# Query tiles projected in pairs of 256 columns, and early output pieces of 256 columns, in the segments without a turn

## The chip, the cores and the metric

The kernel runs on all 8 NeuronCores of one Trainium2 chip, one program for every core, each with half of one batch's queries. The metric is the device time in microseconds of the slowest core.

## The reference

A small language-model tower: token embedding with sparse additions, grouped attention (32 query heads, 8 key heads, head size 16), and a feed-forward part with ternary weights and 8-bit activations. Only the attention's projections matter here.

```python
W_eff = W.at[token_indices].add(delta);  h = W_eff[x]              # x: 4 x 1024 ids, 512 columns
n = layernorm(h)
q = (n @ Wq).reshape(b, s, 32, 16)                                 # Wq: 512 x 512
k = (n @ Wk).reshape(b, s, 8, 16);  v = (n @ Wv).reshape(b, s, 8, 16)
attn = softmax(q @ k^T * 16 ** -0.5) @ v
h = h + attn @ Wo                                                  # Wo: 512 x 512
h = h + bitlinear(layer_norm(gelu(silu(bitlinear(h, w1, b1)))), w2, b2)
```

## The kernel before

A core owns 512 queries (four tiles of 128 tokens) against the 1024 keys of its batch. The attention is a hand-ordered software pipeline over 16 segments, `SEGMENTS` (key group g, half of the queries), eight steps each: 128 steps k, preceded by a lead of 13 steps (`LEAD`) with negative k. n = k + 13 counts from the lead's start. The same loop is written out once for each engine (lines 603, 779, 933 and 1190).

In step k PE does, in this order: the two halves of unit k + 13 (raw scores of 128 queries against 1024 keys, line 1135, into PSUM banks 0 to 3 in pairs), two score items (line 1151), whatever `BESIDE` puts in the step, the weighing of step k - 2 (line 1167), and, two steps behind every second segment (k = 18, 34, 50 and so on), the turn of the outputs (line 1179). DVE reduces each unit to its row maxima (line 735); a unit's bank pair is free for the unit two further on when the reduction has read it (line 1126). After the eighth unit of a segment DVE forms the maxima's rows (lines 744 to 749), SP sends them through DRAM (lines 469 and 476), and the scores of that segment wait for them (line 1145). ACT takes the exponentials of the scores (line 897), copies a segment's outputs (line 903) and sums absolute weights (line 921, at the steps of `ABS_STEPS`). After a turn DVE takes reciprocals and multiplies (lines 757 and 759).

Score items, turns and the pieces of `BESIDE` share three PSUM banks in rotation (`S2_BANKS`); a use waits for the reader of the use three before (`free_bank`, line 981).

The pieces of `BESIDE` are what the change touches. `QK_PARTS` lists the projected parts: a key half each for 0 and 3, and query parts (m, a), 128 output rows by one tile of 128 tokens. Parts 4 to 7 are early: PE projects (line 1007, four f32 matmuls over the contraction, which the profile shows as eight records), ACT writes the high f16 part (line 859), and in the next step DVE, ahead of its reduction, writes the low part (line 711). Parts from `LATE_QUERIES` on: ACT copies to one of two buffers in `select` (line 910), and POOL splits into high and low (lines 566 and 568). SP then stores and loads a pair of tiles at fixed segments (`store_part`, `load_part`). `query` parts stand at n = 0, 1, 3, 5 and at k = 2, 10, 18, ... 74. The early output pieces (`project_early`, line 1050) project one tile's attention onto 128 of 512 columns at k = 86, 90, 94, 98, 101, 105, 109, 113; DVE adds each to the residual in the next step (line 768).

Of the kernel before, what the change touches and what calls it, by code (L numbers as in the profile page):

```python
# [15 lines left out]
F32 = mybir.dt.float32  # L16
# [4 lines left out]
ALU = mybir.AluOpType  # L21
# [153 lines left out]
def attention_semaphores(nc, stack):  # L175
    def sem(name):
# [74 lines left out]


QK_PARTS = [("k", 0, 0), ("q", 0, 0), ("q", 0, 1), ("k", 1, 0)] + \
           [("q", m, half * HT + a) for half in range(QH) for m in range(QM) for a in range(HT) if (half, m) != (0, 0)]
FIRST_KEYS, FIRST_QUERIES, LAST_KEYS = 0, (1, 2), 3
FIRST_PARTS = 4
LATE_QUERIES = 8

SELECTIONS, NEXT_KEYS = 2 + TILE_HEADS, 1 + TILE_HEADS
PLACED_GROUPS = 2  # L260
# [1 line left out]

BESIDE = [(-1, "values", 0), (0, "query", 4), (1, "query", 5), (2, "keys", 0), (3, "query", 6), (4, "keys", 1),
          (5, "query", 7), (6, "values", 1), (7, "values", 2), (9, "values", 3), (10, "values", 4), (12, "values", 5),
          (13, "values", 6), (14, "values", 7)] + \
         [(LEAD + 2 + 8 * (i - LATE_QUERIES), "query", i) for i in range(LATE_QUERIES, len(QK_PARTS))] + \
         [(LEAD + 78 + 4 * i, "turned", i) for i in range(HT)] + [(LEAD + 86 + 4 * i - i // 4, "out", i) for i in range(HT * DC)]


def beside_at(n):

    return [(kind, which) for step, kind, which in BESIDE if step == n]


def query_half(i):

    _, m, a = QK_PARTS[i]
    return m, a // HT  # L280
# [6 lines left out]
def core_programs(nc, S, F, M, A, ffn):  # L287
# [3 lines left out]
    with ExitStack() as ctx:  # L291
# [93 lines left out]
            return (x_own, x_other)[t // OT][:, :, t % OT * P:(t % OT + 1) * P]  # L385

        def beside_bank(kind, which):
            return banks[:, S2_BANKS[use_at[kind, which] % len(S2_BANKS)], 0:BANK if kind in ("keys", "turned") else P]

        def part_of(i):  # L390

            kind, n, a = QK_PARTS[i]
            if kind == "k":
                return k_parts[:, :, n * BANK:(n + 1) * BANK], ps_k[:, n, :]
            to = q_parts[:, :, n, a * P:(a + 1) * P]
            return to, ps_q[:, a * P:(a + 1) * P] if i in FIRST_QUERIES else beside_bank("query", i)

        def late_query(i):

            return select[:, i % 2].rearrange("p s n -> p (s n)").bitcast(F32)  # L400

        def part_scale(i):
            return scale[:, 0:1] if QK_PARTS[i][0] == "q" else scale[:, 1:2]
# [30 lines left out]
        def _(sp):  # L434
# [43 lines left out]
            def store_part(n):  # L478

                m, half = n % QM, n // QM  # L480
                sp.wait_ge(S.qk_lo, (FIRST_PARTS + HT * n) if n else max(FIRST_QUERIES) + 1)
# [43 lines left out]
        def _(pool):  # L525
# [36 lines left out]
            def split_query(i):  # L562

                parts, _ = part_of(i)
                pool.wait_ge(S.q_copied, i - LATE_QUERIES + 1)
                pool.tensor_copy(parts[:, 0], late_query(i)).then_inc(S.qk_split, 1)
                pool.wait_ge(S.qk_split, i - LATE_QUERIES + 1)
                pool.tensor_tensor(parts[:, 1], late_query(i), parts[:, 0], ALU.subtract).then_inc(S.qk_lo, 1)

            for t in range(TB):  # L570

# [61 lines left out]
        def _(dve):  # L633
# [128 lines left out]

            def early_residual(i):

                t, n = divmod(i, DC)
                to = M.h[:, t, n * P:(n + 1) * P]
# [44 lines left out]
        def _(act):  # L811
# [143 lines left out]
        def _(pe):  # L955
# [497 lines left out]
def first_vector_stages(dve, S, M, mark, link):  # L1453
# [302 lines left out]
```

## Time and profile before

| | us |
|---|---|
| three runs | 317.63, 318.49, 319.3; median 318.49 |
| the profiled execution | 315.18 |
| its slowest core's span (core 6) | 313.3 |
| spans of the eight cores | 307.9 to 313.3 |
| busy: PE, DVE, ACT, POOL | 278.7, 260.8, 243.2, 109.8 |

The profile is of one execution, on its slowest core. The page gives busy time by engine, slices of the span, and groups of instructions by line. The timeline lists instructions in order of time: start, duration, engine, line, operation, tiles and shape, count, and in brackets the engine's idle time ahead of it with what ended that. Where a row merges several instructions, its duration runs from the first one's start to the last one's end. Ends of matmuls are modelled; the distances between their starts are measured.

### The profile page before, as it was taken

Reading aid. Unit: us, or ns where it says so; the run is one execution under the profiler, and the core shown is the slowest. Engines: PE = TensorE matmul, PEld = TensorE weight load, DVE = VectorE, ACT = ScalarE, POOL = GpSimd, SP = SyncE. Lnnn points to the kernel's source line nnn. Section 1 sums busy time; section 2 is a strip of 40 time slices with the busy share of each in tenths; the row PEclk is TensorE's granted clock in tenths of the full one; section 3 lists DMA queues with packets and bytes.
Section 4 is the critical chain, followed back from the end, with each engine's and each line's share of the span. In section 5 each row is a group of like instructions: output and inputs, shape, how many; then the busy total and the mean of one; then the engine's idle time right before and its main releaser. Section 6 shows DMA issues by size and latency. Waiting matters only on the chain.

```text
span 313.3 us, 6173 instructions; the slowest of 8 cores (307.9 to 313.3 us)
## 1 busy us (share of the span) xinstructions
PE 278.7 (89%) x2251; PEld 126.1 (40%) x2258; DVE 260.8 (83%) x389; ACT 243.2 (78%) x452; POOL 109.8 (35%) x176
## 2 busy tenths in 40 slices
PE   4669899999999999999999999999998973785985
PEld 4258745633333333433233344343235431244542
DVE  2664388988999999999998899888885799999690
ACT  2357547588999899999999996787886997997352
POOL 6747400011010533468850003440540475334110
PEclk9979999999999999999999999999999999697899
DMA  3994737253311331233143302010150000000001
GB/s 99 133 135 147 269 103 168 60 150 94 95 38 60 94 90 33 71 94 121 58 150 94 87 10 69 5 35 2 36 236 0 1 1 0 2 0 0 33 37 66
DMA packets 15158, 23.31 MB, mean 74 GB/s; under 512 B 3384, under 2 KB 10392, under 8 KB 14872
## 3 DMA queue, kind: packets, MB, share of 16 engines
q0 software_dynamic: 3600, 12.85, 15.9%
q1 hardware_dynamic: 11528, 10.07, 11.1%
q8 instruction: 18, 0.29, 0.4%
q14 instruction: 12, 0.10, 0.1%
HBM read 19.50 MB, written 3.34 MB: 73 GB/s over the span
## 4 chain that ended last, share of the span: by engine, by line
PE 57%; DVE 22%; DMA 6%; issue 6%; ACT 5%; POOL 2%; SPq 0%; ACTq 0%; DVEq 0%; POOLq 0%
PE banks L1167 18%; PE banks L1135 18%; PE banks L1007 4%; DVE unit_max L735 4%; DMA h<-in_W,idx 3%; PE banks L1050 3%; DVE work L1572 2%; DVE work L1562 2%; DVE f_ymx L1578 2%; PE banks L1151 2%; DMA max_dram<-max_turned 2%; PE banks L1658 2%; DVE work L1493 2%; ACT probs L897 2%; PE banks L1023 2%
## 5 line engine op out<-in xcount | busy, mean ns | idle before, releaser
L735 DVE TENSOR_REDUCE unit_max<-banks 128x1 f32<-128x1024 f32 x128 | 148.4, 1214 | 9.9 <-PE banks L1135 9.1
L897 ACT ACTIVATE probs<-banks 128x512 f32<-128x512 f32 x256 | 138.1, 603 | 15.5 <-PE banks L1151 13.5
L1167 PE MATMUL banks<-probs,v 128*32 128x256 f32 x1024 | 81.6, 391 | 0.7 <-ACT o L903 0.5
L1151 PE MATMUL banks<-q,k 50*128 50x512 f16 x256 | 76.9, 382 | 2.4 <-DMA q<-max_dram 1.0
L1135 PE MATMUL banks<-k,q 48*128 48x512 f16 x256 | 77.2, 381 | 0.6 <-DVE k L412 0.2
L1167 PEld LDWEIGHTS banks<-probs,v 128*32 128x32 f32 x1024 | 20.3, 108 | 42.8 <-ACT probs L897 27.9
L1135 PEld LDWEIGHTS banks<-k,q 48*128 48x128 f16 x256 | 14.7, 94 | 48.3 <-DVE unit_max L735 31.5
L1151 PEld LDWEIGHTS banks<-q,k 50*128 50x128 f16 x256 | 17.3, 93 | 12.1 <-ACT probs L897 4.3
L1409 PE MATMUL banks<-w1q,xq_t 128*128 128x512 bf16 x62 | 16.4, 418 | 4.2 <-ACT xq_t L1423 4.1
L1007 PE MATMUL banks<-x_own_t,wq_sb 128*128 128x128 f32 x128 | 18.3, 286 | 0.0
L1007 PEld LDWEIGHTS banks<-x_own_t,wq_sb 128*128 128x128 f32 x128 | 15.5, 191 | 5.8 <-ACT probs L897 3.7
L623 POOL TENSOR_SCALAR work<-work,w_scale 128x1024 f32<-128x1024 f32 x8 | 8.9, 1116 | 25.0 <-PE banks L1151 13.4
L1629 ACT ACTIVATE k<-banks,minus_round 128x1024 bf16<-128x1024 f32 x8 | 8.9, 1108 | 11.2 <-PE banks L1650 11.2
L921 ACT ACTIVATE junk<-work 128x1024 bf16<-128x1024 f32 x16 | 17.2, 1074 | 0.0
L559 POOL DMA_DIRECT2D work<-in_w1t x8 | 4.5, 569 | 35.0 <-DMA q<-max_dram 32.2
L1658 PE MATMUL banks<-w2q,k 128*128 128x512 bf16 x62 | 15.8, 400 | 1.1 <-ACT k L1629 0.7
L1650 PE MATMUL banks<-ident,work 128*128 128x128 f32 x64 | 10.0, 312 | 5.0 <-DVE work L1590 5.0
L1493 DVE SCALAR_TENSOR_TENSOR work<-banks,c_a,b_sb 128x512 f32<-128x512 f32 x16 | 11.4, 744 | 2.4 <-PE banks L1409 2.2
L559 POOL DMA_DIRECT2D work<-in_w2t x8 | 6.2, 769 | 16.5 <-DMA q<-max_dram 16.5
L1409 PEld LDWEIGHTS banks<-w1q,xq_t 128*128 128x128 bf16 x64 | 6.6, 105 | 12.5 <-ACT xq_t L1423 4.6
L1650 PEld LDWEIGHTS banks<-ident,work 128*128 128x128 f32 x64 | 8.5, 162 | 7.4 <-issue 6.8
L1432 POOL TENSOR_SCALAR c_veps<-f_mv 128x1 f32<-128x1 f32 x4 | 1.3, 319 | 26.6 <-DVE f_mv L1466 26.6
(185 smaller groups left out, 430.0 us busy)
## 6 DMA issues: line engine op xcount, KB each, us to landing
work<-in_w1t POOLq DMA_DIRECT2D x8, 512.0 KB, 6.3
work<-in_w2t POOLq DMA_DIRECT2D x8, 512.0 KB, 5.3
q_dram<-w2q SPq DMA_DIRECT2D x24, 64.0 KB
q<-q_dram SPq DMA_DIRECT2D x14, 96.0 KB
k<-k_dram SPq DMA_DIRECT2D x4, 288.0 KB, 5.9
wo_sb<-in_wo POOLq DMA_DIRECT2D x2, 512.0 KB, 4.8
b_sb<-in_b POOLq DMA_DIRECT2D x2, 512.0 KB, 4.9
ln_g_sb<-in_ln_g SPq DMA_DIRECT2D x1, 1024.0 KB, 4.9
```

What stands on the lines that cost most here:

```text
L559: pool.dma_start(dst if w == 0 else dst.rearrange("p (c n) -> p c n", c=rows), src).then_inc(S.ffn_w[w][n], 16)
L735: dve.tensor_reduce(unit_max[:, s % 2, c:c + 1], banks[:, bank:bank + 2, :], AXY, ALU.max).then_inc(S.s1_read, 1)
L897: act.activation(probs[:, k % SLOTS, x], score_bank(use_at["item", k, x]), ACT.Exp).then_inc(S.exp, 1)
L921: act.activation(abs_junk, chunk[piece], ACT.Abs, accum_out=abs_part[:, w, c:c + 1]).then_inc(S.abs, 1)
L1007: last = pe.matmul(out, wq[:, c, m * P:(m + 1) * P], x_tile(a)[:, c], start=(c == 0), stop=(c == DC - 1))
L1135: last = pe.matmul(banks[:, S1_BANKS[n % 2] + half, :], q6[rows, queries, g * TILE_HEADS + j, a * P:(a + 1) * P], k6[rows, g, half * BANK: ...
L1151: pe.matmul(score_bank(use), k6[rows, g, kt * P:(kt + 1) * P], q6[rows, half, g * TILE_HEADS:(g + 1) * TILE_HEADS, :], start=True, stop=Tr ...
L1167: last = pe.matmul(banks[j * VW:(j + 1) * VW, PV_BANK, 0:HQ], v[:, kt, g, :], probs[:, k % SLOTS, x, jt, :], start=(kt == 0), stop=(kt == ...
L1409: last = pe.matmul(out, M.xq_t[:, t, c * P:(c + 1) * P], M.w1q[:, c, chunk(n)], start=(c == 0), stop=(c == DC - 1))
L1493: dve.scalar_tensor_tensor(out=M.u[:, t, chunk(c)], in0=bank_of_use(M, ("u", t, c)), scalar=col(M.a1, t), in1=M.b1[:, chunk(c)], op0=ALU.m ...
L1650: last = pe.transpose(out[:, c * P:(c + 1) * P], u[:, t, ic * P:(ic + 1) * P], M.ident[:])
L1658: last = pe.matmul(out, yq_t[:, t, c * P:(c + 1) * P], M.w2q[:, c, :], start=(c == 0), stop=(c == IC - 1))
```

## The change

Query parts from index 4 on become pairs of token tiles, 256 columns in one piece: two early ones (n = 0 and 3) instead of four, and five late ones (k = 10, 26, 42, 58, 74) instead of ten. The late buffer holds 256 columns and is single. The output pieces are 256 columns wide, four (k = 86, 94, 101, 109) instead of eight. ACT's, DVE's and POOL's instructions on them double in columns and halve in number.

```diff
 QK_PARTS = [("k", 0, 0), ("q", 0, 0), ("q", 0, 1), ("k", 1, 0)] + \
-           [("q", m, half * HT + a) for half in range(QH) for m in range(QM) for a in range(HT) if (half, m) != (0, 0)]
+           [("q", m, half * HT) for half in range(QH) for m in range(QM) if (half, m) != (0, 0)]
-LATE_QUERIES = 8
+LATE_QUERIES = 6
+OUT_PIECES = 2
-BESIDE = [(-1, "values", 0), (0, "query", 4), (1, "query", 5), (2, "keys", 0), (3, "query", 6), (4, "keys", 1),
-          (5, "query", 7), (6, "values", 1), (7, "values", 2), (9, "values", 3), (10, "values", 4), (12, "values", 5),
+BESIDE = [(-1, "values", 0), (0, "query", 4), (2, "keys", 0), (3, "query", 5), (4, "keys", 1), (6, "values", 1), (7, "values", 2), (9, "values", 3), (10, "values", 4), (12, "values", 5),
           (13, "values", 6), (14, "values", 7)] + \
-         [(LEAD + 2 + 8 * (i - LATE_QUERIES), "query", i) for i in range(LATE_QUERIES, len(QK_PARTS))] + \
-         [(LEAD + 78 + 4 * i, "turned", i) for i in range(HT)] + [(LEAD + 86 + 4 * i - i // 4, "out", i) for i in range(HT * DC)]
+         [(LEAD + 10 + 16 * (i - LATE_QUERIES), "query", i) for i in range(LATE_QUERIES, len(QK_PARTS))] + \
+         [(LEAD + 78 + 4 * i, "turned", i) for i in range(HT)] + [(LEAD + 86 + 8 * i - i // 2, "out", i) for i in range(HT * OUT_PIECES)]
...
+        def tokens_of(i):
+            a = QK_PARTS[i][2]
+            return slice(a * P, (a + (1 if i in FIRST_QUERIES else HT)) * P)
...
-        def late_query(i):
-            return select[:, i % 2].rearrange("p s n -> p (s n)").bitcast(F32)
+        def late_query():
+            return select[:, 0:2].rearrange("p i s n -> p (i s n)").bitcast(F32)
...
-                if i >= LATE_QUERIES + 2:
-                    act.wait_ge(S.qk_lo, i - 1)
-                act.activation(late_query(i), beside_bank("query", i), ACT.Copy,
+                if i > LATE_QUERIES:
+                    act.wait_ge(S.qk_lo, i)
+                act.activation(late_query(), beside_bank("query", i), ACT.Copy,
...
                 for c in range(DC):
-                    last = pe.matmul(out, wq[:, c, m * P:(m + 1) * P], x_tile(a)[:, c], start=(c == 0),
+                    last = pe.matmul(out, wq[:, c, m * P:(m + 1) * P], x_own[:, c, tokens_of(i)], start=(c == 0),
...
-                t, n = divmod(i, DC)
+                t, n = divmod(i, OUT_PIECES)
-                    last = pe.matmul(beside_bank("out", i), M.at_t[:, t, c * P:(c + 1) * P], M.wo[:, c, n * P:(n + 1) * P],
+                    last = pe.matmul(beside_bank("out", i), M.at_t[:, t, c * P:(c + 1) * P], M.wo[:, c, out_columns(n)],
```

## Rows read from the trace of the kernel before

**Rows 1.** The page: busy time by engine, and the granted PE clock in 40 slices.

```profile
PE 278.7 (89%) x2251; PEld 126.1 (40%) x2258; DVE 260.8 (83%) x389; ACT 243.2 (78%) x452; POOL 109.8 (35%) x176
...
PEclk9979999999999999999999999999999999697899
```

**Rows 2.** Timeline of PE, steps 42 to 44 (start, duration, instruction, count).

```profile
116.44 0.39 PE L1135 MATMUL banks<-k,q 48*128 48x512 f16 x1
...
116.98 1.16 PE L1007 MATMUL banks<-x_own_t,wq_sb 128*128 128x128 f32 x8
...
118.64 0.39 PE L1135 MATMUL banks<-k,q 48*128 48x512 f16 x1
...
119.74 0.39 PE L1135 MATMUL banks<-k,q 48*128 48x512 f16 x1
```

**Rows 3.** Timeline of DVE, steps 19 to 26 and 42 to 43.

```profile
88.27 9.13 DVE L735 TENSOR_REDUCE unit_max<-banks 128x1 f32<-128x1024 f32 x8
...
118.60 0.17 DVE L744 TENSOR_SCALAR max_parts<-unit_max 128x8 f16<-128x8 f32 x1
...
119.28 1.23 DVE L735 TENSOR_REDUCE unit_max<-banks 128x1 f32<-128x1024 f32 x1
```

**Rows 4.** Timeline of PE, two trains of f32 matmuls, of 128 and 512 columns.

```profile
85.83 0.61 PE L1007 MATMUL banks<-x_own_t,wq_sb 128*128 128x128 f32 x4
...
241.12 3.60 PE L1392 MATMUL banks<-wo_sb,x_own_t 128*128 128x512 f32 x8
```

**Rows 5.** Timeline of DVE behind the turns of steps 18, 34, 50, 66.

```profile
87.64 0.26 DVE L757 RECIPROCAL rec<-banks 128x16 f32<-128x16 f32 x1 [0.34 <-PE banks L1179]
...
109.43 2.35 DVE L735 TENSOR_REDUCE unit_max<-banks 128x1 f32<-128x1024 f32 x2
...
129.27 0.26 DVE L757 RECIPROCAL rec<-banks 128x16 f32<-128x16 f32 x1 [0.20 <-PE banks L1179]
...
129.90 3.47 DVE L735 TENSOR_REDUCE unit_max<-banks 128x1 f32<-128x1024 f32 x3
...
150.93 2.35 DVE L735 TENSOR_REDUCE unit_max<-banks 128x1 f32<-128x1024 f32 x2
```

**Rows 6.** Timeline of PE, where steps 26, 58 and 69 start.

```profile
95.34 0.39 PE L1135 MATMUL banks<-k,q 48*128 48x512 f16 x1
...
137.01 0.39 PE L1135 MATMUL banks<-k,q 48*128 48x512 f16 x1
...
152.20 0.39 PE L1135 MATMUL banks<-k,q 48*128 48x512 f16 x1
```

**Rows 7.** Timeline of ACT, behind the absolute sum of step 90.

```profile
183.51 0.23 ACT L921 ACTIVATION_READ_ACCUMULATOR junk<-work 128x1 f32 x1
```

**Rows 8.** Timeline of PE in the lead: the piece at n = 0, and unit 7.

```profile
42.03 1.16 PE L1007 MATMUL banks<-x_own_t,wq_sb 128*128 128x128 f32 x8
...
51.89 0.60 PE L1135 MATMUL banks<-k,q 48*128 48x512 f16 x2
```

**Rows 9.** Timeline of DVE in the lead, n = 1.

```profile
43.63 0.35 DVE L711 SCALAR_TENSOR_TENSOR w2q<-banks,scale,w2q 128x128 f16<-128x128 f32 x1 [0.26 <-ACT w2q L859]
43.90 1.22 DVE L735 TENSOR_REDUCE unit_max<-banks 128x1 f32<-128x1024 f32 x1
```

**Rows 10.** Timeline of PE at step 8, the wait for the second segment's maxima.

```profile
71.85 0.39 PE L1151 MATMUL banks<-q,k 50*128 50x512 f16 x1 [0.63 <-DMA q<-max_dram]
```

**Rows 11.** Timeline of PE, steps 99, 101 and 114.

```profile
196.20 0.39 PE L1151 MATMUL banks<-q,k 50*128 50x512 f16 x1 [0.47 <-DVE h L768]
...
198.19 0.39 PE L1135 MATMUL banks<-k,q 48*128 48x512 f16 x1
...
217.30 0.39 PE L1135 MATMUL banks<-k,q 48*128 48x512 f16 x1
```

**Rows 12.** Timeline of DVE behind the turn of step 98.

```profile
195.23 0.26 DVE L757 RECIPROCAL rec<-banks 128x16 f32<-128x16 f32 x1 [0.30 <-PE banks L1179]
...
196.06 1.21 DVE L735 TENSOR_REDUCE unit_max<-banks 128x1 f32<-128x1024 f32 x1
```

More of the change, by code:

```diff
@@ L261 @@
 WEIGHTS_AFTER, SQUARES_AFTER, SQUARES_AT = 5, 4, TB - 1
-BESIDE = [(-1, "values", 0), (0, "query", 4), (1, "query", 5), (2, "keys", 0), (3, "query", 6), (4, "keys", 1),
-          (5, "query", 7), (6, "values", 1), (7, "values", 2), (9, "values", 3), (10, "values", 4), (12, "values", 5),
+BESIDE = [(-1, "values", 0), (0, "query", 4), (2, "keys", 0), (3, "query", 5), (4, "keys", 1), (6, "values", 1), (7, "values", 2), (9, "values", 3), (10, "values", 4), (12, "values", 5),
           (13, "values", 6), (14, "values", 7)] + \
-         [(LEAD + 2 + 8 * (i - LATE_QUERIES), "query", i) for i in range(LATE_QUERIES, len(QK_PARTS))] + \
-         [(LEAD + 78 + 4 * i, "turned", i) for i in range(HT)] + [(LEAD + 86 + 4 * i - i // 4, "out", i) for i in range(HT * DC)]
+         [(LEAD + 10 + 16 * (i - LATE_QUERIES), "query", i) for i in range(LATE_QUERIES, len(QK_PARTS))] + \
+         [(LEAD + 78 + 4 * i, "turned", i) for i in range(HT)] + [(LEAD + 86 + 8 * i - i // 2, "out", i) for i in range(HT * OUT_PIECES)]
 def beside_at(n):
     return [(kind, which) for step, kind, which in BESIDE if step == n]
-def query_half(i):
-    _, m, a = QK_PARTS[i]
-    return m, a // HT
 WARM_UP = 8
@@ L387, in beside_bank, with out_columns @@
         def beside_bank(kind, which):
-            return banks[:, S2_BANKS[use_at[kind, which] % len(S2_BANKS)], 0:BANK if kind in ("keys", "turned") else P]
+            columns = {"keys": BANK, "turned": BANK, "query": HQ, "values": P, "out": D // OUT_PIECES}[kind]
+            return banks[:, S2_BANKS[use_at[kind, which] % len(S2_BANKS)], 0:columns]
+        def tokens_of(i):
+            a = QK_PARTS[i][2]
+            return slice(a * P, (a + (1 if i in FIRST_QUERIES else HT)) * P)
+        def out_columns(n):
+            return slice(n * D // OUT_PIECES, (n + 1) * D // OUT_PIECES)
         def part_of(i):
@@ L394, in part_of @@
                 return k_parts[:, :, n * BANK:(n + 1) * BANK], ps_k[:, n, :]
-            to = q_parts[:, :, n, a * P:(a + 1) * P]
+            to = q_parts[:, :, n, tokens_of(i)]
             return to, ps_q[:, a * P:(a + 1) * P] if i in FIRST_QUERIES else beside_bank("query", i)
-        def late_query(i):
-            return select[:, i % 2].rearrange("p s n -> p (s n)").bitcast(F32)
+        def late_query():
+            return select[:, 0:2].rearrange("p i s n -> p (i s n)").bitcast(F32)
         def part_scale(i):
@@ L480, in store_part @@
                 m, half = n % QM, n // QM
-                sp.wait_ge(S.qk_lo, (FIRST_PARTS + HT * n) if n else max(FIRST_QUERIES) + 1)
+                sp.wait_ge(S.qk_lo, (FIRST_PARTS + n) if n else max(FIRST_QUERIES) + 1)
                 for i in range(3):
@@ L565, in split_query @@
                 pool.wait_ge(S.q_copied, i - LATE_QUERIES + 1)
-                pool.tensor_copy(parts[:, 0], late_query(i)).then_inc(S.qk_split, 1)
+                pool.tensor_copy(parts[:, 0], late_query()).then_inc(S.qk_split, 1)
                 pool.wait_ge(S.qk_split, i - LATE_QUERIES + 1)
-                pool.tensor_tensor(parts[:, 1], late_query(i), parts[:, 0], ALU.subtract).then_inc(S.qk_lo, 1)
+                pool.tensor_tensor(parts[:, 1], late_query(), parts[:, 0], ALU.subtract).then_inc(S.qk_lo, 1)
             for t in range(TB):
@@ L763, in early_residual @@
             def early_residual(i):
-                t, n = divmod(i, DC)
-                to = M.h[:, t, n * P:(n + 1) * P]
+                t, n = divmod(i, OUT_PIECES)
+                to = M.h[:, t, out_columns(n)]
                 dve.wait_ge(F.wo_early, i + 1)
@@ L1002, in query @@
             def query(i):
-                _, m, a = QK_PARTS[i]
+                m = QK_PARTS[i][1]
                 _, out = part_of(i)
                 for c in range(DC):
-                    last = pe.matmul(out, wq[:, c, m * P:(m + 1) * P], x_tile(a)[:, c], start=(c == 0),
+                    last = pe.matmul(out, wq[:, c, m * P:(m + 1) * P], x_own[:, c, tokens_of(i)], start=(c == 0),
                                      stop=(c == DC - 1))
@@ L1043, in project_early @@
             def project_early(i):
-                t, n = divmod(i, DC)
+                t, n = divmod(i, OUT_PIECES)
                 pe.wait_ge(F.at, t + 1)
@@ L1461, in stats_h1 @@
         if t < HT:
-            dve.wait_ge(S.h1_early, DC * (t + 1))
+            dve.wait_ge(S.h1_early, OUT_PIECES * (t + 1))
         else:
```

## The prediction

> **What bounds the kernel now.** The page first: PE is busy for 89% of the span, DVE for 83%, ACT for 78%, and PE's clock is at its upper level through all the attention steps [rows 1]. That says who could be the bound, not who is, so next comes PE's timeline over two steps of the loop. A plain step (two unit halves, two scores, one round of weighing) starts 1.107 us after the one before and PE has no gap in it; step 42, which carries one query piece, takes 2.196 us [rows 2]. One 128-column piece costs PE 1.089 us, and PE feels all of it.
>
> DVE's timeline is the second view. Eight reductions in a row take 9.13 us, and one alone 1.21, so they follow each other every 1.131 us [rows 3]. That is longer than PE's 1.107. In plain steps PE draws away from DVE by 0.024 us a step and is held only because it may be no more than two units ahead: unit n+2 needs unit n read. When that happens can be read off: the reduction that starts at 150.93 ends 1.214 us later, and PE's unit two further on starts at 152.20, 0.057 us after that end [rows 5, 6]. So there are two clocks. DVE needs per segment of eight steps 8 x 1.131 = 9.05, plus 0.68 for the row maxima (after step 42 the next reduction starts 0.68 behind the maxima's first instruction [rows 3]), plus in a turn segment 0.63 for the reciprocal and the product (from 129.27 to the reduction at 129.90 [rows 5]): 9.7 without a turn, 10.4 with one. PE needs 8 x 1.107 = 8.86, plus 1.09 for a piece, plus about 0.59 for a turn: 9.95 and 10.5. In a turn segment the two are level now; in the other segments PE leads by 0.2. This is the thing to see: a piece that stands in a turn segment rides almost free beside DVE, and one that stands in another segment is paid in full.
>
> **What a piece of 256 columns costs.** Two trains of f32 matmuls bracket it [rows 4]: four records of 128 columns take 0.61 us with the last one's 0.275, so 0.112 apart; eight of 512 columns take 3.60 with the last one's 0.592, so 0.430 apart. Between them, on a line in the columns, 256 columns come to 0.218. A piece is eight records, and 1.089 - 8 x 0.112 = 0.195 is switching in and out: 8 x 0.218 + 0.195 = 1.94 us, against 2.18 for two small pieces. Bounds: 1.75 (nothing for switching) and 2.18 (nothing saved). I take 1.94: 0.24 saved a pair, 2.6 us for all eleven pairs (two early, five late, four of the output), and 0.85 more for each segment that keeps a piece.
> The Trainium skill (TensorE: Matmul & The Clock Gate, Back-to-back issue gap) speaks for the change more strongly: it gives some 81 ns per matmul in a sustained stream of 128 columns against about 109 for one of 256. With two streams per f32 record, that would be 88 record pairs saving 2 x (2 x 81 - 109) = 106 ns each, an estimate of 9 us. The trace disagrees: the 128-column records stand 112 ns apart, little over two bare streams at 2.4 GHz, and nothing near 2 x 81.
>
> **Late queries.** Before, pieces stand at steps 2, 10, 18, ... 74; after, pairs at 10, 26, 42, 58, 74. Each of these five segments is PE's, so each pays 0.85: +4.24. The absolute sums on ACT at steps 10, 26, 58 and 74 stay covered.
> Step 2 gives nothing. PE waits in step 8 for the segment's maxima from DRAM (0.63 us of named wait, and the start at 71.85 is the landing's [rows 10]); that chain starts from the unit before the piece, so PE would only wait 1.09 us longer. The bound on the other side is a gain of up to 1.09 if the transfer were quicker with PE ahead.
> Steps 18, 34, 50 and 66 lose their piece, and now DVE holds PE. I take the first reduction behind the turn, moved forward by what DVE idled for the turn itself (0.34 at 87.64, 0.20 at 129.27, none at 34 and 66; some 0.03 of each is hand-over), then five further starts, its length and the 0.057: 6.93 us to the earliest start of the next piece's step.
> Step 26: 87.96 + 6.93 = 94.89, now 95.34 [rows 3, 5, 6]. Step 42: 109.43 + 6.93 = 116.36, now 116.44 [rows 2, 5]. Step 58: 129.73 + 6.93 = 136.66, now 137.01. Before step 74 DVE holds PE already, from step 69 on [rows 5, 6], so nothing is gained. The four gain 0.45, 0.08, 0.35 and 0: -0.88, where PE alone would gain 4 x 1.09. DVE catches up in the next large piece, but that catching up is of no use to anyone: PE can't bank a lead.
>
> **Early queries.** These stand ahead of step 0, where PE has only 0.53 us of unit work per unit and DVE its 1.131. The pairs stand at n = 0 and 3, with nothing at n = 1 and 5. The low part on DVE is queued ahead of the next reduction and waits for ACT's high part [rows 9], and with the longer piece it and the reductions behind it wait 0.85 longer. Walking on from 42.03, where the first piece starts [rows 8]: today it takes 1.09, the low part starts 0.50 later (that is ACT's high part), and the reduction 0.27 after that, at 43.90 [rows 9]. With 256 columns the piece ends at 43.97 and each part takes some 0.12 more (0 to 0.35), so the low part starts at 44.6, unit 1's reduction at 45.0 and ends at 46.24, and unit 3 starts at 46.30, PE having been ready at 45.58. Second piece 46.84 to 48.78, low part to 49.87, unit 4's reduction to 51.0, unit 6 at 51.06 instead of 50.38, unit 7 at 52.69 against 51.89 now [rows 8]. Two idle stretches of 0.7 against savings of 0.48: +0.8, of which 0.1 is lost again at a reduction that is waited for anyway at unit 12. Step 0 starts +0.7 later, and so does the DRAM chain before it. Bounds: -0.5 (only PE counts) and +0.9.
>
> **Output pieces.** Before at 86, 90, 94, 98, 101, 105, 109, 113; after 86, 94, 101, 109. Pieces 86 and 94: +1.70. Step 90 then has the last absolute sum without cover: the sum's last instruction keeps ACT until 183.74 and the exponentials behind it wait, with the piece or without it [rows 7], so dropping 1.09 us of PE gives only about 0.15. At step 98 a real waste goes: PE waits for the residual's bank, behind the turn's product on DVE [rows 11, 12]. Without that piece and its residual the first reduction comes at 195.60 instead of 196.06, so step 101 can start at 195.60 + 1.214 + 0.057 = 196.87 instead of 198.19; then with the larger piece step 102 at 199.92, step 109 (DVE again, 0.42 for the residual) at 208.12, step 110 at 211.17, step 114 at 215.6 instead of 217.30 [rows 11]. DVE, and with it the last maxima, gain about 1.6. Sum of this part: 1.70 - 0.15 - 1.6 = -0.05. Bounds: -1.2 and +0.9.
>
> POOL's splits double in columns and halve in number; they wait for ACT, and SP stores a part at the same steps as before, a segment and more ahead of its use. The single copy buffer is read 16 steps before it is written again. Both cost nothing; were a split late by over 8 us, SP and the maxima queued behind it would stop PE.
>
> **Sum.** 0.70 + 4.24 - 0.88 - 0.05 = +4.0 us. The profiled run took 315.18 us (span 313.3), so its like would be 319.2; that run is 1% below the median of 318.49, and all terms lie in the loop, which every run has. Forecast: 322.5 us, slower by 1.2%.
>
> **Rivals.**
> A, the saved 2.6 us of PE reach the end. Then segments average out: -2.6 + 0.7 = -1.9, 316.6 us. For it: PE's chain holds the pieces of 128 columns as its own links, and PE has no gaps. Against: the rows at 150.93 and 152.20, where PE is seen held by DVE. It decides if PE may lag and lead by more than a step. Chance 0.07. With the figure of the Trainium skill above it would be about -8 us; the trace leaves that no chance of its own.
> B, DVE holds PE but less than I reckon: the early part costs nothing and step 2 yields half its 1.09, 318.49 + 4.0 - 0.7 - 0.5, and a further microsecond in the turn segments, 320.3 us or below. Chance 0.11.
> C, more waiting: 256 columns cost the full 2.18, 5 x 0.24 + 4 x 0.24 more, 324.7 us. This is also the case in which the change does half the pieces and no less work. Chance 0.06.
> D, PE idles for some 2 us before step 8 (1.0 now, plus 1.09) and twice 0.7 earlier, and the granted clock falls to its lower level, as at the end of the kernel after long gaps [rows 1]; some 3 us of matmuls take twice as long, 325.5 us. Chance 0.06. Nothing in the attention steps shows it so far.
> The forecast itself has 0.70.
>
> **Numbers.** Range 319.8 to 325.0 us: it takes in the forecast with its bounds, most of B, and C. A measurement of this kernel can tell some 0.5% (1.6 us) from no change. Slower by more: 0.82; within: 0.11; faster by more: 0.07.
>
> **What would show it.** Right: steps 10, 26, 42, 58 and 74 take 3.05 us on PE, eight records 0.218 apart; in segments 18, 34, 50 and 66 DVE's reductions run back to back, PE's steps are 1.131 instead of 1.107, and PE's idle time there is put down to the reductions (line 735 of before); the wait before step 8 grows to about 2 us; step 0 starts 0.7 later; from step 98 on 1.6 us come back. Wrong: records of 256 columns closer than 0.2 or no closer than 0.224, turn segments under 10.2 us, or a PE clock below its upper level before step 120.

## The result and the profile after

The changed kernel is slower by 0.68%: 318.88 us against 317.24 for the kernel before (medians of 20 runs each), ratio 1.0068 with a 95% interval of 1.0047 to 1.0089, some 2.15 us. The ratio leaves out the runs in a slower state of the chip (343.1 and 344.09 us before, 336.71 after), without which the medians are 318.8 and 316.6. The sign was forecast, the size was not: +4.0 us became half of that, and 318.88 lies under the range of 319.8 to 325.0. Two things make up the 3.6 us between 318.88 and the forecast of 322.5, in about equal parts. One is the base: 318.49 was the median of the three runs shown ahead of the prediction, against 316.6 here and 317.3 to 317.6 beside the later experiments. The other is the sum, 1.85 us too large.

The page of after, on its slowest core (span 317.4, time 319.24), first the lines that answer to [rows 1], then the costliest groups (busy time, mean ns of one, idle time ahead of them and its releaser):

```profile
PE 280.1 (88%) x2170; PEld 120.9 (38%) x2170; DVE 259.5 (82%) x383; ACT 242.1 (76%) x445; POOL 108.5 (34%) x166
...
PEclk9979999979999999999999999999999998598799
...
L1170 PE MATMUL banks<-probs,v 128*32 128x256 f32 x1024 | 82.3, 394 | 2.9 <-ACT o L906 2.8
L1138 PE MATMUL banks<-k,q 48*128 48x512 f16 x256 | 77.6, 385 | 3.9 <-DMA q<-q_dram 1.8
```

Lines of after stand three below those of before: unit 1138, scores 1154, weighing 1170, query pieces 1010, output pieces 1053, reductions 738. PE has 81 matmul records fewer and is no less busy. Three things are new on this core: the granted clock dips in the ninth slice (63 to 71 us), PE waits 2.8 us in all for ACT's copies of the outputs (line 906; 0.5 before), and 1.8 us for queries from DRAM.

The first step of the reading is PE's timeline around the wide pieces, steps 42 and 101, which answers to [rows 2]:

```profile
118.82 0.39 PE L1138 MATMUL banks<-k,q 48*128 48x512 f16 x1
...
119.35 1.99 PE L1010 MATMUL banks<-x_own_t,wq_sb 128*128 128x256 f32 x8
121.28 0.64 PE L1170 MATMUL banks<-probs,v 128*32 128x256 f32 x8
121.85 0.39 PE L1138 MATMUL banks<-k,q 48*128 48x512 f16 x1
...
201.97 0.39 PE L1138 MATMUL banks<-k,q 48*128 48x512 f16 x1
...
202.51 1.99 PE L1053 MATMUL banks<-wo_sb,x_own_t 128*128 128x256 f32 x8
204.43 0.64 PE L1170 MATMUL banks<-probs,v 128*32 128x256 f32 x8
```

A wide piece takes 1.93 us from its first matmul to the weighing behind it, and its step 3.03. That is the 1.94 and 3.05 of the prediction. The second record starts 0.320 us behind the first, the others 0.216 apart, where 0.218 was forecast.

The second is the segment of step 34, which has lost its piece. DVE and then PE, with the turn between:

```profile
110.70 0.17 DVE L747 TENSOR_SCALAR max_parts<-unit_max 128x8 f16<-128x8 f32 x1
...
111.25 0.21 DVE L760 RECIPROCAL rec<-banks 128x16 f32<-128x16 f32 x1
111.49 0.42 DVE L762 TENSOR_TENSOR attn<-banks,rec 128x256 f32<-128x256 f32 x1
111.84 9.13 DVE L738 TENSOR_REDUCE unit_max<-banks 128x1 f32<-128x1024 f32 x8
121.00 0.17 DVE L747 TENSOR_SCALAR max_parts<-unit_max 128x8 f16<-128x8 f32 x1
...
122.49 2.36 DVE L738 TENSOR_REDUCE unit_max<-banks 128x1 f32<-128x1024 f32 x2 [0.87 <-PE banks L1138]
```

```profile
109.41 0.64 PE L1170 MATMUL banks<-probs,v 128*32 128x256 f32 x8 [0.28 <-ACT o L906]
109.98 0.66 PE L1182 MATMUL banks<-ident,o 128*128 128x128 f32 x4
...
113.11 0.39 PE L1138 MATMUL banks<-k,q 48*128 48x512 f16 x1
...
114.24 0.39 PE L1138 MATMUL banks<-k,q 48*128 48x512 f16 x1
```

DVE has no gap from 110.70 to 121.00; its period with a turn is 10.30 us. PE's units start 1.13 us apart, DVE's distance, where in [rows 2] they start 1.10 apart. The saved piece has become waiting. Behind the wide piece it is DVE that idles, 0.87 us.

To see what each part of the timeline did, the tables below give distances between the starts of PE's units (the first row of line 1138, or 1135 before, in each step), the median of the eight cores. From step 18 on most of these distances agree within 0.03 us on all cores. Those that don't are steps 10 to 18, which are up to 2.2 us longer on a core whose clock is low there, and 66 to 74 (in some kernels 58 to 66), up to 1.6 us longer on some cores, of which more below. The column of steps 0 to 10 has a spread of up to 5 us between the cores of one execution, so its means are rough. The last column of the second table is another reading of the timed runs: the mean of all eight cores' spans against that of the kernel before on the same chip. It is steadier than the slowest core; its 95% intervals are 0.3 to 0.6 us to either side.

| us | 10-18 | 18-26 | 26-34 | 34-42 | 42-50 | 50-58 | 58-66 | 66-74 | 74-86 | 86-90 | 90-98 | 98-114 | 10-114 |
|---|---|---|---|---|---|---|---|---|---|---|---|---|---|
| before | 10.70 | 10.59 | 10.57 | 10.53 | 9.94 | 10.62 | 9.98 | 10.60 | 17.58 | 5.52 | 11.35 | 24.95 | 142.94 |
| after | 11.50 | 10.04 | 11.37 | 10.30 | 10.78 | 10.19 | 10.78 | 10.25 | 18.39 | 6.35 | 12.00 | 23.10 | 145.04 |
| turn_side | 10.44 | 11.36 | 10.31 | 11.37 | 9.65 | 11.37 | 10.53 | 11.37 | 17.33 | 6.35 | 12.00 | 23.10 | 145.17 |

| us | to step 0 | steps 0-10, mean | steps 10-114 | mean core, to before |
|---|---|---|---|---|
| before | 18.05 | 15.51 | 142.94 | |
| after | 18.66 | 15.23 | 145.04 | +1.9 |
| only_late | 18.05 | 15.53 | 145.37 | +2.1 |
| only_early | 18.66 | 14.83 | 143.20 | -0.1 |
| only_out | 18.05 | 15.99 | 142.56 | -0.7 |
| filled | 18.66 | 14.82 | 145.00 | +1.6 |
| before_half | 16.75 | 16.99 | 142.47 | -0.8 |
| after_half | 16.54 | 17.98 | 143.06 | -0.1 |
| first_at_2 | 18.66 | 15.45 | 144.19 | +0.9 |
| placed | 18.05 | 15.17 | 141.97 | -1.3 |
| turn_side | 18.66 | 14.77 | 145.17 | +2.1 |
| early_load | 18.66 | 19.13 | 144.98 | +6.4 |

"To step 0" counts from the first unit's start. (For after, the kernel before was timed apart from it; +1.9 is 313.6 less the 311.7 of the runs beside the parts.) What follows step 114 takes 95.0 us in the mean of before's cores and 95.2 in after's.

### The profile page after: what moved, and what is told of

The parts are those of the page before. It is cut to its first block, busy times and chain, and to the rows that moved or that the text cites. A ratio compares the mean times of both kernels' runs of the same rounds, so it can differ in the third digit from the quotient of the medians.

```text
span 317.4 us, 5973 instructions; the slowest of 8 cores (310.2 to 317.4 us)
## 1 busy us (share of the span) xinstructions
PE 280.1 (88%) x2170; PEld 120.9 (38%) x2170; DVE 259.5 (82%) x383; ACT 242.1 (76%) x445; POOL 108.5 (34%) x166
## 4 chain that ended last, share of the span: by engine, by line
PE 46%; DVE 22%; ACT 12%; issue 10%; POOL 4%; DMA 4%; SPq 0%; ACTq 0%; DVEq 0%; POOLq 0%
PE banks L1170 13%; PE banks L1138 12%; ACT probs L900 9%; PE banks L1010 5%; DVE unit_max L738 4%; DVE f_ymx L1581 3%; PE banks L1154 2%; PE banks L1053 2%; DVE work L1575 2%; DVE work L1565 2%; DMA max_dram<-max_turned 2%; PE banks L1661 2%; DVE work L1496 2%; DMA q<-max_dram 2%; PE banks L1001 2%
## 5 line engine op out<-in xcount | busy, mean ns | idle before, releaser
L738 DVE TENSOR_REDUCE unit_max<-banks 128x1 f32<-128x1024 f32 x128 | 148.3, 1215 | 14.3 <-PE banks L1138 13.8
L1154 PEld LDWEIGHTS banks<-q,k 50*128 50x128 f16 x256 | 16.6, 93 | 11.3 <-ACT probs L900 5.1
L1412 PE MATMUL banks<-w1q,xq_t 128*128 128x512 bf16 x64 | 17.5, 433 | 3.6 <-ACT xq_t L1426 3.6
L626 POOL TENSOR_SCALAR work<-work,w_scale 128x1024 f32<-128x1024 f32 x8 | 8.9, 1116 | 24.9 <-PE banks L1154 12.5
L1661 PE MATMUL banks<-w2q,k 128*128 128x512 bf16 x64 | 16.7, 411 | 0.6 <-ACT k L1632 0.6
L1010 PE MATMUL banks<-x_own_t,wq_sb 128*128 128x256 f32 (+1 forms) x72 | 16.1, 366 | 0.0
L1010 PEld LDWEIGHTS banks<-x_own_t,wq_sb 128*128 128x128 f32 x72 | 12.0, 190 | 4.0 <-ACT probs L900 2.1
L617 POOL TENSOR_SCALAR work<-work,w_scale 128x1024 f32<-128x1024 f32 x8 | 8.9, 1117 | 6.4 <-PE banks L1154 6.3
```

The source lines that it names most:

```text
L738: dve.tensor_reduce(unit_max[:, s % 2, c:c + 1], banks[:, bank:bank + 2, :], AXY, ALU.max).then_inc(S.s1_read, 1)
L1010: last = pe.matmul(out, wq[:, c, m * P:(m + 1) * P], x_own[:, c, tokens_of(i)], start=(c == 0), stop=(c == DC - 1))
L1154: pe.matmul(score_bank(use), k6[rows, g, kt * P:(kt + 1) * P], q6[rows, half, g * TILE_HEADS:(g + 1) * TILE_HEADS, :], start=True, stop=Tr ...
L1412: last = pe.matmul(out, M.xq_t[:, t, c * P:(c + 1) * P], M.w1q[:, c, chunk(n)], start=(c == 0), stop=(c == DC - 1))
L1661: last = pe.matmul(out, yq_t[:, t, c * P:(c + 1) * P], M.w2q[:, c, :], start=(c == 0), stop=(c == IC - 1))
```

## The experiments

### One part at a time

`only_late`: the five late pairs alone; the early and the output pieces as before.

```diff
+         [(LEAD + 10 + 16 * (i - LATE_QUERIES), "query", i) for i in range(LATE_QUERIES, len(QK_PARTS))] + \
          [(LEAD + 78 + 4 * i, "turned", i) for i in range(HT)] + [(LEAD + 86 + 4 * i - i // 4, "out", i) for i in range(HT * OUT_PIECES)]
```

> The five late pairs alone (steps 10, 26, 42, 58, 74); early parts and output pieces as before. Theory 1, DVE holds PE in the turn segments: steps 10 to 78 take 2.4 us more than before, as the intervals of the changed kernel add up (+0.81 in each of five segments, -0.55, -0.23, -0.44, -0.41 in the four with a turn). Theory 2, PE also idles in step 3 for queries from DRAM once step 2 has no piece, and on some cores its clock then falls: steps 2 to 10 are some 1 us shorter where it does not and 1 to 3 us longer where it does; slowest core +2.5 to +4 us. Rival, the matmul savings reach the end: -1.2 us.

Measured: ratio 1.0072 (1.0036 to 1.0108). The loop from 10 to 114 is 2.43 us longer: the five segments with a wide piece grow by 0.80 to 0.84 each, the four without one give back 1.62. This part alone is the whole loss.

`only_early`: the two early pairs alone.

```diff
-BESIDE = [(-1, "values", 0), (0, "query", 4), (1, "query", 5), (2, "keys", 0), (3, "query", 6), (4, "keys", 1),
-          (5, "query", 7), (6, "values", 1), ...
+BESIDE = [(-1, "values", 0), (0, "query", 4), (2, "keys", 0), (3, "query", 5), (4, "keys", 1), (6, "values", 1), ...
```

> The two early pairs alone. Theory: unit 0 to unit 7 takes 0.7 us more, step 0 comes 0.6 us later; steps 0 to 10 wait for transfers anyway and step 2 keeps its piece, so 0 to +0.6 us at the end, and no fall of the clock in step 3. Rival, PE alone counts: -0.5 us.

Measured: 0.9989 (0.9949 to 1.0028). Step 0 starts 0.61 us later as reckoned, but steps 0 to 10 then take 14.83 us instead of 15.51. In this execution the lead's loss is gone before the loop's fixed part begins. Steps 0 to 10 differ by 4.4 us between its cores, so the firmer sign is the mean core of the timed runs, 0.1 us under before with an interval of 0.6 to either side. Steps 26 to 34 take 10.84 us here against 10.57 before, on all cores, and the cause of that stays open.

`only_out`: the four wide output pieces alone.

```diff
-         ... [(LEAD + 86 + 4 * i - i // 4, "out", i) for i in range(HT * DC)]
+         ... [(LEAD + 86 + 8 * i - i // 2, "out", i) for i in range(HT * OUT_PIECES)]
```

> The four wide output pieces alone. Theory: steps 86 to 114 take 0.4 us less than before (+0.83, -0.19, +0.83, -1.84, from the changed kernel's intervals), nothing else moves: -0.4 us. Rival, wide pieces always cost in segments without a turn: +0.5 us or more.

Measured: 0.9975 (0.9933 to 1.0016). Steps 10 to 114 give 0.38 us: 86 to 90 and 94 to 98 cost 0.83 each, 90 to 94 gives 0.19, and 98 to 114 gives 1.88. The times alone can't tell this from no change; the distances in the trace are the same on all cores.

### Is it DVE that holds the segments without a piece?

Both kernels with reductions that read half of the keys, so that the maxima leave out the other half. This is the test of the two clocks: it takes 0.5 us from every reduction and leaves PE its work.

```diff
-                dve.tensor_reduce(unit_max[:, s % 2, c:c + 1], banks[:, bank:bank + 2, :], AXY,
+                dve.tensor_reduce(unit_max[:, s % 2, c:c + 1], banks[:, bank:bank + 1, :], AXY,
```

> The kernel before with DVE's reductions reading only the first 512 of a unit's 1024 columns, so that the maxima are those of half the keys and a reduction takes about 0.7 us instead of 1.21. Its partner is after_half. If PE's work sets the segments as before: steps 34 to 42 stay at 10.5 us and 42 to 50 at 9.9.

> The changed kernel with the same half reductions. If DVE's reductions hold PE in the turn segments without a piece: steps 34 to 42 fall from 10.30 to 9.6 us (8 x 1.107 + 0.59 + 0.13 for the wait for ACT's copy), 18 to 26 and 50 to 58 from 10.0 and 10.2 to 9.8 or less, 26 to 34 and 42 to 50 stay at 11.4 and 10.8, and from step 10 to 114 the loop becomes no longer than before_half's (0 to 1 us less) where the changed kernel's is 2.1 us longer. Rival, ACT or the turn's own chain holds them: 34 to 42 stays at 10.2 or above, and the 2 us between the pair remain.

Measured: before_half 0.9954 (0.9919 to 0.9989), after_half 0.9976 (0.9938 to 1.0014). From step 10 to 114 the two lie 0.59 us apart, 142.47 and 143.06, where with whole reductions it was 2.10. The turn segments of after fall from 10.04, 10.30, 10.19 and 10.19 to 9.80. On PE and DVE, core 1 of after_half, the segment of step 34:

```profile
105.95 0.64 PE L1170 MATMUL banks<-probs,v 128*32 128x256 f32 x8 [0.29 <-ACT o L906]
106.52 0.66 PE L1182 MATMUL banks<-ident,o 128*128 128x128 f32 x4
...
108.21 0.39 PE L1138 MATMUL banks<-k,q 48*128 48x512 f16 x1
...
109.32 0.39 PE L1138 MATMUL banks<-k,q 48*128 48x512 f16 x1
```

```profile
109.96 0.69 DVE L738 TENSOR_REDUCE unit_max<-banks 128x1 f32<-128x512 f32 x1 [0.41 <-PE banks L1138]
```

DVE now waits for PE, PE's units are 1.11 apart, and the wait for ACT's copy of the outputs is still there, 0.29 us. So 1.5 of the 2.1 us are DVE's hold. The wait for the copy takes its own share: 9.80 is 8.86 for the steps, 0.59 for the turn and 0.35 more, most of it the wait ahead of the turn that a piece used to cover. With DVE out of the way a turn segment gives 0.8 us when it loses its piece (10.60 to 9.80), and not 1.09.

### Steps 2 and 3

In after the piece of step 2 is gone. PE comes to unit 16 (step 3) early. On five cores (0, 1, 2, 5 and 7) the queries of the next pair are not there yet; on the other three it waits some 0.7 us for DVE. SP's queue and PE on core 7 of after:

```profile
57.38 0.65 SPq L479 DMA_DIRECT2D q<-max_dram  x2
58.07 1.54 SPq L496 DMA_DIRECT2D q<-q_dram  x2
59.65 2.53 SPq L487 DMA_DIRECT2D q_dram<-w2q  x3
```

```profile
62.48 0.39 PE L1138 MATMUL banks<-k,q 48*128 48x512 f16 x1
...
65.43 0.37 PE L1138 MATMUL banks<-k,q 48*128 48x512 f16 x1 [1.77 <-DMA q<-q_dram]
...
65.97 0.92 PE L1170 MATMUL banks<-probs,v 128*32 128x256 f32 x8
66.82 0.61 PE L1138 MATMUL banks<-k,q 48*128 48x512 f16 x1
...
68.80 0.60 PE L1138 MATMUL banks<-k,q 48*128 48x512 f16 x1
...
70.29 0.39 PE L1138 MATMUL banks<-k,q 48*128 48x512 f16 x1
...
73.40 0.39 PE L1154 MATMUL banks<-q,k 50*128 50x512 f16 x1 [0.51 <-DMA q<-max_dram]
```

The queries are loaded behind the maxima. PE waits, and behind the wait the weighing takes 0.92 instead of 0.64 and a unit's matmul 0.60 instead of 0.39. The clock by windows of the same stretch (window, length, then busy time and count of PE, PEld, DVE, ACT and POOL, granted clock, DMA share, GB/s), first core 7, then core 0:

```profile
63.00:68.00 5.00, 3.23 (x30) 0.79 (x32) 3.11 (x6) 2.56 (x5) 0.39 (x1) 0.82 0.83 205
```

```profile
63.00:68.00 5.00, 5.00 (x56) 1.29 (x56) 4.54 (x6) 4.58 (x9) 0.00 (x0) 1.00 0.40 119
```

In this execution the clock fell there on cores 1, 2, 5 and 7 (units 15 and 16 lie 2.73 to 4.59 us apart), and not on 0, 3, 4 and 6 (1.87 to 2.35). Steps 0 to 10 took 16.6 us in the mean on the four, 13.8 on the others. So a third theory stood beside DVE's hold and the pieces' lengths: that this fall is the loss. `filled` puts five matmuls of 512 columns, whose results nobody reads, where the piece was, against it:

```diff
+                if k == 2:
+                    for _ in range(FILL):
+                        pe.matmul(banks[:, PV_BANK, :], hot[:, 0:P], d_hm, start=True, stop=True)
```

> The changed kernel with five matmuls of 512 columns in step 2 whose results are never read, 1.08 us of work where the piece of step 2 was. Theory 2, the wait for queries and the clock that falls behind it cost the slowest core 2 us or more: no core shows a lower clock between 60 and 75 us, steps 2 to 10 take about 11 us on every core instead of 10 to 15, and the kernel is 1 to 2 us faster than the changed one, about +0.5 us against before. If the clock is not the matter: as the changed kernel, +2.1 us, or +1 more.

Measured: 1.0046 (1.0009 to 1.0084). The clock fell on one core, where none was expected, rather than on four. Steps 2 to 10 take 10.0 to 13.1 us, and steps 0 to 10 shorten from 15.23 to 14.82; of the loss 1.6 us stay in the mean core, and steps 10 to 114 are as in after (145.00). The fall isn't what makes the change slow. The kernel before has falls between 55 and 76 us as well, on two cores of its profiled execution, and so has only_out, which is no slower than before.

`first_at_2` puts the first late pair at step 2, where a narrow piece was before, and nothing at step 10.

```diff
-         [(LEAD + 10 + 16 * (i - LATE_QUERIES), "query", i) ...
+         [(LEAD + (10 + 16 * (i - LATE_QUERIES) if i > LATE_QUERIES else 2), "query", i) ...
```

> The changed kernel with its first late pair at step 2 instead of step 10. Theory 2: PE waits between steps 2 and 8 for DRAM anyway (queries at step 3, maxima at step 8), so the pair is free there and covers the wait in which the clock falls: steps 2 to 10 take 10.5 to 11.2 us on all cores with no lower clock at 60 to 70 us, steps 10 to 18 fall from 11.50 to some 10.3 (the absolute sum of step 10 is then uncovered), the kernel gains 1.2 to 2 us on the changed one and stands at 0 to +1 us against before. If step 2 is not free: steps 2 to 10 grow by up to 1.9 us and the kernel equals the changed one, +2 us.

Measured: 1.0034 (1.0003 to 1.0066). Units 15 and 16 are 3.03 us apart on seven cores, the piece's own step with no wait, and the clock falls on no core. Steps 2 to 10 take 10.78 on four cores, as expected, but 11.3 to 13.4 on the others: on four cores PE waits 1.9 to 2.2 us for the maxima of step 8, a wait that was to be covered. Steps 0 to 10 take 15.45, 0.2 more than in after, and 10 to 114 takes 0.85 less. Steps 10 to 18 give back 1.06 of the piece's 1.93 us (11.50 to 10.44). The mean core gives 1.0 us of after's 1.9 back. So the piece costs 1.06 us at step 10 and some 0.2 at step 2, among the waits for transfers.

`early_load` leaves after as it is and has SP issue the load of the second pair between the store and the load of the first maxima.

```diff
+                if s == 0:
+                    load_part(1)
                 sp.wait_ge(S.max_st, 16 * (s + 1))
...
-                if s == 0:
-                    load_part(1)
```

> The changed kernel with the second load of queries issued right behind the store of the first maxima instead of behind their load. If PE's wait in step 3 is for these queries' transfer: unit 16 starts 1 to 2 us earlier after unit 15 on the disturbed cores, fewer cores show a lower clock at 60 to 70 us; the maxima of step 0 come up to 1.5 us later, so at the end -1 to +0.5 us against the changed kernel. If the wait is for something else: unit 16 as in the changed kernel, 1.9 to 4.6 us after unit 15.

Measured: 1.0161 (1.0109 to 1.0212). The wait at unit 16 is gone (1.11 to 1.54 between the units), and a worse one has come; PE on core 0 of early_load:

```profile
58.61 0.39 PE L1138 MATMUL banks<-k,q 48*128 48x512 f16 x1
...
62.41 0.60 PE L1154 MATMUL banks<-q,k 50*128 50x512 f16 x1 [3.41 <-DMA q<-max_dram]
...
63.37 2.07 PE L1001 MATMUL banks<-work 128*128 128x128 f32 x8
```

The maxima of step 0 stand behind that load, PE idles 3.41 us, the clock falls on all eight cores (the matmuls of line 1001 take 2.07 for eight, 1.16 at the full clock), and steps 0 to 10 take 19.13 us. I had allowed 1.5 us at most for the later maxima, and measured a whole wait and a clock fall on top.

### Other places

`turn_side` has the wide late pieces in the segments with a turn: steps 2, 18, 34, 50 and 66.

```diff
-         [(LEAD + 10 + 16 * (i - LATE_QUERIES), "query", i) ...
+         [(LEAD + 2 + 16 * (i - LATE_QUERIES), "query", i) ...
```

> The changed kernel with its five late pairs at steps 2, 18, 34, 50 and 66, so that the wide pieces stand in the segments with a turn and the others have none. Theory 1 by its two clocks: a turn segment is then PE's, 8 x 1.107 + 1.92 + 0.59 = 11.4 us; a segment without turn and piece is DVE's, 9.05 + 0.68 = 9.7 us, or with an absolute sum ACT's, about 10.4 (26 to 34, 58 to 66); so 34 to 50 takes 21.1 us (changed kernel 21.1, before 20.5): no better than the changed kernel in the loop, and steps 2 to 10 without a fall of the clock, 0 to +2 us against before. Rival, a turn segment has DVE's time free for a piece of any width: 34 to 42 stays under 10.8 and the kernel is 1 us faster than before.

Measured: 1.005 (1.0014 to 1.0086). A turn segment with a wide piece takes 11.37, and what follows it 9.65 (42 to 50) to 10.53. On DVE, core 0 of turn_side, the segments of steps 34 and 42:

```profile
107.36 0.26 DVE L764 RECIPROCAL rec<-banks 128x16 f32<-128x16 f32 x1 [0.93 <-PE banks L1186]
107.66 0.42 DVE L766 TENSOR_TENSOR attn<-banks,rec 128x256 f32<-128x256 f32 x1
108.00 9.13 DVE L742 TENSOR_REDUCE unit_max<-banks 128x1 f32<-128x1024 f32 x8
117.16 0.17 DVE L751 TENSOR_SCALAR max_parts<-unit_max 128x8 f16<-128x8 f32 x1
...
117.70 9.10 DVE L742 TENSOR_REDUCE unit_max<-banks 128x1 f32<-128x1024 f32 x8
```

DVE idles 0.93 us for the turn, which stands behind the wide piece, and then has no gap through the turn segment and the next. PE, with the wide piece and the turn, sets the turn segment, and DVE the one behind it: a pair of segments costs 21.0 us here (11.37 + 9.65) and 21.1 in after (10.30 + 10.78), against 20.5 before (10.53 + 9.94).

`placed` is built on before: wide output pieces at 86, 90, 101 and 109, and the narrow late piece of step 18 at 14.

```diff
+         [(LEAD + (14 if i == LATE_QUERIES + 2 else 2 + 8 * (i - LATE_QUERIES)), "query", i) for i in range(LATE_QUERIES, len(QK_PARTS))] + \
+         [(LEAD + 78 + 4 * i, "turned", i) for i in range(HT)] + [(LEAD + k, "out", i) for i, k in enumerate((86, 90, 101, 109))]
```

> The kernel before with wide output pieces at steps 86, 90, 101 and 109 (90 instead of 94, so that the absolute sum of step 90 is covered), and the late part of step 18 (a turn) at step 14 (an absolute sum without cover). By where each engine holds the step: steps 90 to 98 take 11.1 us instead of 11.36, 98 to 114 take 23.1 instead of 25.0, 86 to 90 6.35 instead of 5.52, 10 to 26 take 21.1 instead of 21.3: -1.4 us in all, ratio about 0.995. Rival, placement does not matter once widths are fixed: -0.4 us as in only_out.

Measured: 0.9967 (0.9935 to 0.9999), 316.6 us. By a little it beats both kernels: 0.97 us less than before from step 10 to 114, and 1.3 us less in the mean core. A wide piece at step 90 lies under ACT's absolute sum only in part (90 to 94 takes 6.67 us, 94 to 98 without a piece 4.70, 11.37 together as before), and 98 to 114 takes 23.28 where 23.1 was expected, so of the 1.4 us expected 1.0 came.

## Why the prediction was right in sign and wrong in size

Term by term, for the loop and the lead (steps 0 to 10 from one execution of each kernel):

| term of the sum | forecast | measured | 
|---|---|---|
| lead, at step 0 | +0.70 | +0.61; at step 10 +0.33 in after, -0.07 in only_early |
| five segments with a late pair | +4.24 | +4.05 |
| four turn segments | -0.88 | -1.62 (0.55, 0.23, 0.43, 0.41, the last on undisturbed cores; 0.35 by the medians) |
| step 2 | 0 | +0.02 (only_late, steps 0 to 10) |
| output pieces | -0.05 | -0.37 |

**The mechanisms that held.** The wide piece costs 1.93 us, 0.80 to 0.84 more than a narrow one where I took 0.85. The step that DVE holds PE in segments 18, 34, 50 and 66 is shown twice: by the timeline (reductions without a gap, PE's units 1.13 apart) and by the two half kernels, in which most of the difference goes. The output part fell out as reckoned in each of its pieces: +0.83 and +0.83 for 1.70, -0.19 for -0.15 under the absolute sum of step 90, -1.85 for -1.6 behind the residual of step 98. The ACT row of step 90 shows the second:

```profile
187.17 1.09 ACT L924 ACTIVATE junk<-work 128x1024 bf16<-128x1024 f32 x1
188.12 0.24 ACT L924 ACTIVATION_READ_ACCUMULATOR junk<-work 128x1 f32 x1
188.21 2.09 ACT L900 ACTIVATE probs<-banks 128x512 f32<-128x512 f32 x4
```

The sum's last instruction starts 2.52 us behind the start of step 90 here and in before [rows 7], and the exponentials follow it, though PE has 1.09 us less to do.

**The base.** The prediction added its sum to 318.49, the median of three runs. Against the 316.6 of this comparison the same sum gives 320.6 and the same range 317.9 to 323.1, which holds the measured 318.88. What the terms below got wrong is the other half of the distance.

**The step that failed first: "Step 0 starts +0.7 later, and so does the DRAM chain before it".** The first half is right (+0.61). PE in the lead of after: ahead of units 3 and 6 it waits for DVE's reductions, 1.14 and 0.61 us, as the walk in the prediction had it:

```profile
44.96 0.60 PE L1138 MATMUL banks<-k,q 48*128 48x512 f16 x2 [1.14 <-DVE unit_max L738]
45.49 1.99 PE L1010 MATMUL banks<-x_own_t,wq_sb 128*128 128x256 f32 x8
...
49.71 0.60 PE L1138 MATMUL banks<-k,q 48*128 48x512 f16 x2 [0.61 <-DVE unit_max L738]
```

The second half I took over to the end of the kernel, and it does not get there. only_early shows it alone: 0.61 later at step 0, 0.68 shorter from 0 to 10, and no loss in the time (mean core -0.1, at most +0.5 by its interval). In steps 0 to 10 PE waits for transfers, and these steps took 14.3 to 17.6 us on the cores of before and 13.5 to 17.9 on those of only_early; the delay ahead of them was not added to that. Costed at nothing, the sum would have been +3.3. Which transfer stays where it was while the lead moves is not settled.

**The second: "The four gain 0.45, 0.08, 0.35 and 0".** They gained 0.55, 0.23, 0.43 and 0.41, so this term was sized 0.74 us too small. I walked forward from DVE rows of one core of the kernel before, and the zero for step 66 rests on a row that is an accident. These are DVE's maxima and POOL's split of weights on core 6 of before:

```profile
149.02 0.95 DVE L744 TENSOR_SCALAR max_parts<-unit_max 128x8 f16<-128x8 f32 x1
```

```profile
148.90 1.04 POOL L616 TENSOR_SCALAR w1q<-work 128x1024 bf16<-128x1024 f32 x1
```

The instruction takes 0.17 at step 42 [rows 3] and here ends with POOL's, so the reduction at 150.93 [rows 5] from which I counted was 0.8 us late. The Trainium skill (SBUF — State Buffer, Who interferes with whom) says that DVE's tensor_scalar can take the pair of ports that DVE shares with GpSimd, and that whichever issues first holds the pair for its whole instruction while the other is blocked; POOL started first, both rows end within 0.03 us of each other (149.97 and 149.94), and the trace agrees. On the same core of after it has its usual length:

```profile
149.28 0.17 DVE L747 TENSOR_SCALAR max_parts<-unit_max 128x8 f16<-128x8 f32 x1
```

and the segment takes 10.19. Other cores of after have the accident in its turn: the instruction, beside the same one of POOL, takes 0.68, 0.33, 0.58 and 0.28 us on cores 1, 2, 5 and 7, and steps 66 to 74 take 0.51, 0.16, 0.40 and 0.11 more than 10.19 there. Where DVE sets the segment it is paid in full; on core 6 of before 0.78 us of it cost 0.33 (10.93 instead of 10.60).

The same thing explains most of the 0.15 by which step 34 gained more than reckoned. On all eight cores of before the instruction takes 0.30 there, beside POOL's split of a query piece, and in after it takes 0.17 (110.70 above), with no split beside it. DVE and POOL on core 6 of before:

```profile
108.09 0.30 DVE L744 TENSOR_SCALAR max_parts<-unit_max 128x8 f16<-128x8 f32 x1
```

```profile
108.07 0.29 POOL L566 CAST w2q<-select 128x128 f16<-128x128 f32 x1 [0.23 <-ACT select L910]
```

The 0.10 at step 18 and the 0.08 at step 50 stay without a cause. The listed mark against the forecast, turn segments under 10.2 us, thus came true in three of four (10.04, 10.19 and 10.19), while the period of DVE itself was 10.30 where 10.4 was reckoned.

**What I said of places in general,** that a piece in a turn segment rides almost free beside DVE, holds at step 34 and not in general: a narrow piece costs 0.23 us there, 0.41 to 0.55 in the other three, and turn_side pays 11.37 for a wide one, 0.84 more than before for the narrow one. Moving the late pairs there changed nothing (10 to 114 is 145.17 against 145.04).

**The third step, a small one,** is the output part's -0.37 for -0.05: its estimates were each 0.04 to 0.25 us too dear.

Together these are 0.70 for the lead, 0.74 for the turn segments, 0.32 for the output part and 0.19 for the late pieces, or 1.95 us too much, which is the distance from +4.0 to the +2.1 us of the loop.

**Rivals.** A (PE's saving reaches the end) falls: the segments don't average out. B, that DVE's hold is smaller and the early part free, was the nearest in mechanism; its free early part is what only_early shows, and its gain in turn segments was 0.7, not 1. Its step 2, half of 1.09 given back, did not come: only_late, which drops the piece of step 2 and leaves the lead alone, takes 15.53 us for steps 0 to 10 against 15.51 before. C falls by the 1.93. D was half right. The wait before step 8 did not grow to 2 us: it is 0.51 on core 7. But a wait for DRAM opened five steps earlier, at unit 16, and the clock did fall behind it, to its lower level on four of eight cores, which was also a listed mark against the forecast. Where the wait before step 8 did reach 2 us, on cores 1, 3 and 5 of first_at_2, no clock fell; behind 2.19 us on core 1 of only_late it did. I had looked for the late transfer in the scores' queue and left out the units' own.

**One trap in the numbers.** The profiled executions took 315.18 and 319.24 us, 4.06 apart, as if the forecast had been exact. Core 7 of after has a clock fall at 66.2 us in it and core 6 of before none in the attention steps. The medians say 2.15 us, the mean cores 1.9, the loop 2.1.

## What to carry to other kernels

Where two engines lock each other within two steps, work can't be saved on one of them: moving it out of a segment pays only down to the other engine's period, and here nearly all that was added to the next was paid (0.80 to 0.84 of 0.84). So put pieces where PE waits for something else anyway (step 2, before a transfer), take them out where another engine is waited for behind them (step 98, the residual), and compare pairs of segments. A delay ahead of a stretch that waits for DRAM should be costed from nothing to its full size, with nothing as a case of its own. And before one row of one core carries a term, look at the same row on the other cores: the 0.95 us that stood for 0.17 cost this forecast 0.4 us.

## What the runs showed of the hardware

- TensorE's clock in the middle of the attention. It fell to its lower level behind an idle time of PE of 1.77 us (core 7 of after) and 3.42 (core 2, whose unit is below), within one of 3.41 (early_load), and not behind 1.18 on core 0. The length of the idle time alone doesn't decide it: the clock fell behind 1.22 us (core 1 of filled), and not behind 2.35 (core 0 of only_early) or 2.22 (core 3 of first_at_2). At the lower level 512 columns in f16 take 0.60 instead of 0.39 us by the rows. On core 2 of after the windows from 63 and 68 us show granted clocks of 0.71 and 0.61, on core 0 1.00 in both.

```profile
65.99 0.58 PE L1138 MATMUL banks<-k,q 48*128 48x512 f16 x1 [3.42 <-DMA q<-q_dram]
```

```profile
62.84 0.37 PE L1138 MATMUL banks<-k,q 48*128 48x512 f16 x1 [1.18 <-DMA q<-q_dram]
```

- With the wait filled by matmuls that nobody reads, the clock fell on one core instead of four. That is one execution of each kernel; only_late had a fall on three cores, only_out on two, placed on none. In the mean core filled is 0.3 us better than after, less than the interval of 0.5.
- The f32 pieces: eight records of 256 columns from start to the next work 1.93 us against 1.09 for eight of 128 columns, so 0.105 us for each 128 further columns of a record. What does not grow with the columns is 0.25 us a piece (1.09 less 8 x 0.105), and that is all that a wider piece saves.
- A reduction of 512 columns takes 0.69 us, of 1024 columns 1.21.
